# Audio tower on eight cores: g1 in the splits of the frames, and the small rows by one broadcast transfer

### What does this kernel compute?

```python
h = layer_norm(frames, g1, b1, 1e-6) @ W + b     # frames: 23 of 1024 per sequence
h = layer_norm(h, g2, b2, 1e-6)                  # 512 wide
h = h + attention(norm(h), Wq, bq, Wk, bk, Wv, bv, Wo, bo)   # 16 heads, 4 groups, rope, causal
h = h + ffn(norm(h), pweight, nweight, exps, ...)            # weight from 4 bits, 512 to 512
```

### Which lines change?

g1 is no longer a pass of its own: the high part is a scaled copy straight from PSUM, and the low part one operation that multiplies and subtracts, both now per block of 128 features since the scale is one value per partition. The SBUF tile for the scaled frames is gone. The three rows g2, b2 and bo come by one broadcast transfer of 768 KB in the SyncE queue; the two spreading products, their transfer and their copy are gone. Wo comes as four transfers over all 128 partitions each, instead of four over 32 partitions each, and its split waits for half of them. Three warm-up products run instead of one. The calls on each engine are put in another order: among others, the first unit of the feed-forward weights and the broadcast now come ahead of Wqkv, and the splits of Wqkv on VectorE come later. (Warm-up products multiply a tile of ones into a bank that is overwritten later.)

```diff
-WARM_UPS = 1
+WARM_UPS = 3
...
+        def turned_block(j, k):
+            t, m = TILES[j]
+            return x_bank[j][k // HALF][:, k % HALF * P:k % HALF * P + m], slice(t, t + m)
...
-            def load_output_bias():
-                sp.dma_start(bo_all, rows_in[2 * HID:3 * HID].partition_broadcast(P)).then_inc(bo_here, 16)
+            def load_row_vectors():
+                sp.dma_start(rows_all[:].rearrange("p a n -> p (a n)"), rows_in.partition_broadcast(P)).then_inc(rows_here, 16)
...
             def load_wo():
                 sp.wait_ge(wqkv_lo_s, WQKV_PIECES)
-                for g in range(GROUPS):
-                    sp.dma_start(wo_raw[quadrant(g)], Wo[g * P:(g + 1) * P].rearrange("(e d) n -> d e n", d=HEAD)).then_inc(wo_here[g], 16)
+                by_head = Wo.rearrange("(g e d) n -> e g d n", e=PER, d=HEAD)
+                for e in range(PER):
+                    sp.dma_start(wo_raw[:, e, :], by_head[e]).then_inc(wo_here[e], 16)
...
             load_rows(0)
             load_w(0)
             load_w(1)
-            load_b()
             load_rows(1)
             load_w(2)
             load_tables()
+            load_w(3)
+            load_b()
+            load_w(4)
             load_rows(2)
-            load_w(3)
-            load_w(4)
             load_gates()
+            load_unit(0)
+            load_row_vectors()
             load_wqkv(0)
             load_wqkv(1)
+            load_unit(1)
             load_wqkv(2)
-            load_unit(0)
-            load_unit(1)
             load_unit(2)
             load_wo()
...
-            def spread_row(r):
-                pe.wait_ge(ident_set, 1)
-                pe.wait_ge(rows_here, 16)
-                bank = wide[:, 2 + r, :]
-                nc.tensor.matmul(bank, ident[:, r:r + 1].broadcast_to([P, P]), rows_raw, start=True, stop=True).then_inc(rows_spread, 1)
...
             x_turn(0, 0)
             x_turn(0, 1)
+            fold_turn(0)
             turn_qkv_bias()
-            spread_row(0)
-            spread_row(1)
             x_product(0, 0)
...
             def x_high(j, i):
-                act.wait_ge(x_scaled, 2 * j + i + 1)
-                nc.scalar.activation(x_half(x_hi, j, i), scaled_half(j, i), ACT.Copy).then_inc(x_hi_s, 1)
+                act.wait_ge(columns_here, 16)
+                act.wait_ge(x_turned, 2 * j + i + 1)
+                for k in range(i * HALF, (i + 1) * HALF):
+                    src, at = turned_block(j, k)
+                    mm = nc.scalar.activation(x_hi[:, k, at], src, ACT.Copy, scale=extra[:, k, 0:1])
+                mm.then_inc(x_hi_s, 1)
...
-            def rows_evacuate():
-                act.wait_ge(rows_spread, 2)
-                nc.scalar.activation(rows_all[:, 0:2, :], wide[:, 2:4, :], ACT.Copy).then_inc(rows_out, 1)
...
-            def x_scale(j, i):
-                m = TILES[j][1]
-                dve.wait_ge(columns_here, 16)
-                dve.wait_ge(x_turned, 2 * j + i + 1)
...
-                nc.vector.tensor_tensor(scaled_half(j, i), src, g1, ALU.mult).then_inc(x_scaled, 1)
-
             def x_low(j, i):
                 dve.wait_ge(x_hi_s, 2 * j + i + 1)
-                split_low(x_half(x_lo, j, i), scaled_half(j, i), x_half(x_hi, j, i)).then_inc(x_lo_s, 1)
+                for k in range(i * HALF, (i + 1) * HALF):
+                    src, at = turned_block(j, k)
+                    nc.vector.scalar_tensor_tensor(out=x_lo[:, k, at], in0=src, scalar=extra[:, k, 0:1],
+                                                   in1=x_hi[:, k, at].bitcast(F32), op0=ALU.mult, op1=ALU.subtract).then_inc(x_lo_s, 1)
...
             def y_centre(j):
                 m = TILES[j][1]
-                dve.wait_ge(rows_out, 1)
+                dve.wait_ge(rows_here, 16)
```

More of the change, by code:

```diff
@@ L187, in audio_tower @@
         wo_here = [sem(f"wo_here{g}") for g in range(GROUPS)]
-        (columns_here, gates_here, rows_here, bo_here, qkv_bias_here, tables_here, out_stored) = map(sem, (
-            "columns_here", "gates_here", "rows_here", "bo_here", "qkv_bias_here", "tables_here", "out_stored"))
-        x_turned, x_scaled, x_hi_s, x_lo_s = map(sem, ("x_turned", "x_scaled", "x_hi_s", "x_lo_s"))
+        (columns_here, gates_here, rows_here, qkv_bias_here, tables_here, out_stored) = map(sem, (
+            "columns_here", "gates_here", "rows_here", "qkv_bias_here", "tables_here", "out_stored"))
+        x_turned, x_hi_s, x_lo_s = map(sem, ("x_turned", "x_hi_s", "x_lo_s"))
         extra_hi_s, extra_lo_s, w_hi_s, y_acc = map(sem, ("extra_hi_s", "extra_lo_s", "w_hi_s", "y_acc"))
@@ L403, in x_turn @@
                 if (j, i) == (1, 0):
-                    pe.wait_ge(x_scaled, 1)
+                    pe.wait_ge(x_lo_s, HALF)
                 elif (j, i) == (2, 1):
-                    pe.wait_ge(x_scaled, 3)
+                    pe.wait_ge(x_lo_s, KX + HALF)
                 for k in range(HALF):
@@ L416, in x_product @@
                     pe.wait_ge(extra_lo_s, 1)
[L417 to L421, removed]
+                pe.wait_ge(x_lo_s, KX * j + k + 1)
                 w_split(pe, k)
@@ L431, in fold_turn @@
                 pe.wait_ge(fold_root, j + 1)
-                pe.wait_ge(rows_out, 1)
                 if j:
@@ L465, in project @@
                     pe.wait_ge(bias_on_set, 1)
-                    pe.wait_ge(x_scaled, 2 * NT - 1)
+                    pe.wait_ge(x_lo_s, NT * KX - HALF)
                 elif j == 1:
@@ L588, in unit_product @@
                 if u == 0:
-                    pe.wait_ge(x_scaled, 2 * NT)
+                    pe.wait_ge(x_lo_s, NT * KX)
                 elif u >= 2:
@@ L614, in _ @@
             x_product(0, 1)
-            fold_turn(0)
             x_product(0, 2)
+            x_product(1, 0)
+            x_product(1, 1)
+            x_product(0, 3)
+            turn_angles()
+            x_product(0, 4)
             x_turn(2, 0)
             x_turn(2, 1)
[L619 to L622, removed]
             x_product(0, 5)
@@ L627, in _ @@
             x_product(1, 3)
-            x_product(2, 0)
[L629 to L634, removed]
+            x_product(1, 4)
+            y_fold(0)
+            fold_turn(1)
+            x_product(1, 5)
+            x_product(1, 6)
+            x_product(2, 0)
             x_product(1, 7)
+            y_fold(1)
             turn_f_bias()
-            y_fold(1)
             x_product(2, 1)
@@ L643, in _ @@
             x_product(2, 6)
+            h_turn(0)
             fold_turn(2)
-            h_turn(0)
+            unit_product(0)
             x_product(2, 7)
             y_fold(2)
+            unit_product(1)
             project(0, 0)
+            h_turn(1)
             project(0, 1)
-            h_turn(1)
-            unit_product(0)
-            unit_product(1)
             project(1, 0)
             k_turn(0)
+            project(1, 1)
             q_turn(0)
-            project(1, 1)
+            unit_product(2)
             h_turn(2)
@@ L664, in _ @@
             k_turn(2)
-            unit_product(2)
+            unit_product(3)
             q_turn(2)
-            unit_product(3)
             values(0)
@@ L672, in _ @@
             unit_product(4)
-            unit_product(5)
             wo_tile(0)
             values(2)
-            unit_product(6)
+            unit_product(5)
             values(3)
@@ L680, in _ @@
             f_turn(0)
+            unit_product(6)
             unit_product(7)
@@ L810, in wo_high @@
             def wo_high(i):
-                for g in range(GROUPS):
-                    act.wait_ge(wo_here[g], 16)
+                for e in range(PER // 2 * i, PER // 2 * (i + 1)):
+                    act.wait_ge(wo_here[e], 16)
                 act.wait_ge(y_acc, NT)
@@ L840, in _ @@
             load_qkv_bias()
-            load_row_vectors()
+            extra_high()
+            x_high(0, 0)
+            w_high(0)
             bias_high()
-            extra_high()
-            w_high(0)
-            x_high(0, 0)
             x_high(0, 1)
-            b_high()
[L848 to L855, removed]
+            w_high(1)
+            w_high(2)
+            x_high(1, 0)
+            w_high(3)
+            w_high(4)
+            x_high(1, 1)
+            w_high(5)
+            coef_high(0)
+            b_high()
             w_high(6)
-            coef_high(0)
             w_high(7)
             x_high(2, 0)
+            gate_tanhs()
             x_high(2, 1)
-            ident_high()
+            angles_evacuate()
+            sums_high()
+            f_bias_high()
+            coef_high(1)
+            unit_tanhs(0, 0)
             wqkv_high(0)
[L863 to L866, removed]
+            unit_tanhs(0, 1)
+            h_normalise(0)
             wqkv_high(1)
-            gate_tanhs()
-            wqkv_high(2)
-            h_normalise(0)
             coef_high(2)
             h_high(0)
-            unit_tanhs(0, 0)
-            unit_tanhs(0, 1)
             unit_tanhs(1, 0)
```

(130 more changed lines are left out.)

30 lines of the change are left out of this document (7 added, 23 removed).

### What does the profiler show before the change?

One profiled execution on the slowest core, in us unless ns is written; L12 is line 12 of the kernel. 1 busy time (PEld: TensorE's weight loads), 2 busy tenths in 40 slices (PEclk: granted clock), 3 DMA queues, 4 the chain that ended last, 5 costly groups with the idle time before them and its releaser, 6 DMA issues.

```text
span 91.4 us, 2033 instructions; the slowest of 8 cores (88.5 to 91.4 us)
## 1 busy us (share of the span) xinstructions
PE 81.1 (89%) x708; PEld 60.1 (66%) x708; DVE 68.9 (75%) x163; ACT 49.7 (54%) x80; POOL 30.0 (33%) x60
## 2 busy tenths in 40 slices
PE   5317999998999997999996899999998999899980
PEld 2016548875667864995994699557573787578970
DVE  0016999899899999998895998788988755946330
ACT  0503846898508238965059993959693833832000
POOL 6700253250873542043350304502079702100000
PEclk9999999999999999999999999999999999999999
DMA  2799899970989739259999915859239000002041
GB/s 25 193 228 212 241 325 318 278 243 12 278 262 366 247 50 320 89 104 247 229 308 274 316 56 162 309 98 329 71 110 371 4 0 0 0 0 79 29 172 57
DMA packets 13718, 16.03 MB, mean 175 GB/s; under 512 B 1079, under 2 KB 11431, under 8 KB 13708
## 3 DMA queue, kind: packets, MB, share of 16 engines
q1 hardware_dynamic: 13416, 15.87, 59.2%
q10 hardware_dynamic: 292, 0.03, 0.3%
HBM read 14.96 MB, written 0.75 MB: 172 GB/s over the span
## 4 chain that ended last, share of the span: by engine, by line
PE 53%; DVE 21%; ACT 9%; DMA 8%; issue 4%; POOL 1%; ACTq 0%; DVEq 0%; POOLq 0%
DMA qkv_bias<-in_qkv_bias 8%; PE s_bank L368 5%; PE s_bank L370 5%; PE s_bank L369 5%; PE wide L370 5%; PE wide L369 5%; PE wide L368 5%; DVE stats L1070 4%; PE unit_bank L595 4%; DVE wqkv_lo L1128 4%; PE wide L388 4%; PE s_bank L525 3%; ACT norm L704 2%; DVE h L1206 2%; PE wide L541 2%
## 5 line engine op out<-in xcount | busy, mean ns | idle before, releaser
L368 PE MATMUL s_bank<-weights,acts 128*128 128x512 f32 (+1 forms) x24 | 11.0, 458 | 0.2 <-DVE weights L1128 0.2
L370 PE MATMUL s_bank<-weights,acts 128*128 128x512 f32 (+1 forms) x24 | 9.7, 404 | 0.0
L369 PE MATMUL s_bank<-weights,acts 128*128 128x512 f32 (+1 forms) x24 | 9.7, 403 | 0.0
L368 PE MATMUL wide<-weights,acts 128*128 128x512 f32 (+2 forms) x24 | 8.6, 360 | 0.0
L370 PE MATMUL wide<-weights,acts 128*128 128x512 f32 (+2 forms) x24 | 8.6, 357 | 0.0
L369 PE MATMUL wide<-weights,acts 128*128 128x512 f32 (+2 forms) x24 | 8.5, 356 | 0.0
L949 POOL TENSOR_TENSOR q_stage<-row_stage,with_sin 128x256 f32<-128x256 f32 (+1 forms) x6 | 4.4, 736 | 11.4 <-DVE with_sin L1254 11.4
L369 PE MATMUL wide<-wqkv_lo,hT_hi 128*128 128x384 f32 (+1 forms) x24 | 8.1, 337 | 0.0
L370 PE MATMUL wide<-wqkv_hi,hT_lo 128*128 128x384 f32 (+1 forms) x24 | 8.1, 337 | 0.0
L368 PE MATMUL wide<-wqkv_hi,hT_hi 128*128 128x384 f32 (+1 forms) x24 | 8.1, 336 | 0.0
L1070 DVE BATCH_NORM_STATS2 stats<-row_stage 128x6 f32<-128x512 f32 (+1 forms) x6 | 3.8, 678 | 4.2 <-DMA row_stage<-in_x_rows 4.2
(11 more groups left out here) (180 smaller groups left out, 217.3 us busy)
## 6 DMA issues: line engine op xcount, KB each, us to landing
unit_stage<-in_ffn_units SPq DMA_DIRECT2D x2, 1024.0 KB, 9.4
q_stage<-in_ffn_units SPq DMA_DIRECT2D x2, 1024.0 KB, 8.2
row_stage<-in_ffn_units SPq DMA_DIRECT2D x2, 1024.0 KB, 5.9
w_stage<-in_ffn_units SPq DMA_DIRECT2D x2, 1024.0 KB, 7.7
w_stage<-in_W SPq DMA_DIRECT2D x3, 512.0 KB, 11.4
w_stage<-in_Wqkv SPq DMA_DIRECT2D x3, 512.0 KB, 5.2
row_stage<-in_x_rows SPq DMA_DIRECT2D x2, 512.0 KB, 8.3
w_stage<-in_Wo SPq DMA_DIRECT2D x4, 256.0 KB, 5.9
```

The costliest lines, as they stand in the source:

```text
L368: nc.tensor.matmul(bank, lh, rh, start=first, stop=False)
L369: nc.tensor.matmul(bank, lh, rl, start=False, stop=False)
L370: return nc.tensor.matmul(bank, ll, rh, start=False, stop=last)
```

### How long did it take before?

| what | value |
|---|---|
| time, median of 3 runs | 94.21 us (93.21 to 95.1) |
| profiled execution, its own time | 93.32 us |
| its span on the slowest core | 91.4 us (cores 88.5 to 91.4) |
| TensorE busy | 81.1 us (89%), 708 products |
| VectorE busy | 68.9 us (75%), 163 instructions |
| ScalarE busy | 49.7 us (54%), 80 instructions |
| GpSimd busy | 30.0 us (33%) |
| chain that ended last | TensorE 53%, VectorE 21%, ScalarE 9%, DMA 8%, issue 4% |
| moved by DMA | 16.03 MB, mean 175 GB/s |

### What did the forecast say?

The prediction took the kernel, where the change acts, as bound by TensorE and its inputs, with VectorE full from 25 us on. It summed 94.2 - 1.6 - 1.0 - 0.4 = 91.2 us, range 88.8 to 94.0.

### Faster or slower?

| what | before | after |
|---|---|---|
| time, median | 93.98 us (93.21 to 95.1, 4 runs) | 105.03 us (103.53 to 105.65, 4 runs) |
| profiled execution, its own time | 93.32 us | 103.53 us |
| its span, slowest core | 91.4 us | 101.7 us (cores 96.9 to 101.7) |
| TensorE busy / not busy | 81.1 / 10.3 us | 86.3 / 15.4 us |
| VectorE busy | 68.9 us | 68.7 us |

The kernel is slower, by some 11 us. The line on TensorE splits the span's 10.3 us: it stood 5.1 us longer, and was busy 5.2 us longer.

A forecast was written before the change was run, and what follows sets the result against it.

The forecast's parts named there:

- The step that failed: Loading Wo over all partitions was taken to lie off the path, so it got no time in the sum.
- the terms it did add up: Gains of 1.6 us before the first product, perhaps 1.0 from VectorE after 25 us, 0.4 from products not waiting for scaled frames.
- The warm-up products: The two further warm-up products were taken to lie off the path, with no time in the sum.
- The first step: At the head, without the products spreading g2 and b2, the first product starts near 11.4 us instead of 13.03: 1.6 us gained.
- The second step: Frames: six scalings leave VectorE (about 3.9 us), low parts become 24 small subtractions (6.5 against 3.9 us): some 1.3 us net gain.
- the 1.0 and 0.4 us: From 25 us on, VectorE is full, so its gain perhaps saves 1 us; products not waiting for scaled frames save 0.4 us.
- The sum of 3 us: Whole kernel: 1.6, 1.0 and 0.4 us taken from 94.2 us, giving 91.2 us.
- The way to the other side: Broadcast and 1024 KB unit ahead of Wqkv delay it near 5.5 us; projections wait, about 96 us; slower by over 2%: 0.10.

### Why was the prediction wrong?

The forecast was 91.2 us, in a range of 88.8 to 94.0 us, and faster; the kernel took 105.03 us. The step that failed is the one that set the loading of Wo at nothing; the terms it did add up, 1.6, 1.0 and 0.4 us, did not reach the end either.

**The main cause is the loading of Wo, which the prediction set aside as lying off the path, without a reason or a price.** Each new transfer of Wo (256 KB) has an outermost dimension of 4, and only about 4 of the 16 DMA engines worked in it: a busy share of 0.26 at 102 GB/s. With the old form, whose outermost dimension is 32, the share was 0.6 to 1.06 at 187 to 250 GB/s. With the old transfers put back alone, the changed kernel took 98.24 us, 6.8 us less (7.6 less by the lowest runs, 95.97 against 103.53). With the new transfers put into the kernel before alone, it took 101.19 us instead of 94.06, 7.1 us more. The two agree, and make up about two thirds of the 11 us. That the transfers cost it is shown; that the outermost dimension is what makes them slow is read from the share.

**How it reached the end.** ScalarE had the second half of Wo's split ahead of the first tile's queries, and TensorE waited 8.0 us for those, from 47.5 to 55.4 us, against 0.9 us before. With that half moved later the time was still 103.04 us: the 3 MB of feed-forward units queued behind Wo came late instead, and ScalarE waited 3.5 us for the first of them. The first product with Wo stood at 65.9 us in the kernel before, well behind the loading, so by its use Wo was off the path. But its splits stand in the fixed orders of two engines and its bytes ahead of others' in one queue, and both were to be looked at. The last 3 us before ScalarE's start (50.4 to 53.4 us) are more than 102 GB/s account for, and stay open.

**The stall was paid twice.** From 49.7 to 59.9 us TensorE's granted clock was 0.5, and 4.5 us of that were work: some 2.2 us lost, an estimate from half speed. From about 63 us it was 0.81 to the end on this core; a pass of 128x512 took 0.26 us where it had taken 0.23. Lower clocks, not more work, are the 5.2 us that TensorE was busy longer. The half clock followed the long stall on every core of all four kernels with the new Wo transfers; the 0.81 is not shown to follow from it. It stood on cores 0, 1, 6 and 7, which ended at 100.3 to 101.7 us, and cores 2 to 5, at full clock from 66 us on, still ended at 96.9 to 101.2 us. The kernel before with the new Wo transfers lost its 7.1 us without it. The warm-up products are innocent of the loss: with one instead of three the kernel took 104.75 us, as the prediction had them off the path.

**The first step, 1.6 us from the missing spreads, was right.** The first product came at 10.0 us on the profiled core, not at the 11.4 us forecast, against 13.0 us before; over all eight cores it came 1.3 us sooner in the median (11.0 to 9.7 us).

**The second step, about 1.3 us of VectorE time from the scalings, was right in size and not in what it buys.** Six scalings (3.85 us) and six wide low parts (3.89 us) became 24 small operations of 6.6 us in all, 1.1 us less. ScalarE's six wide copies (3.6 us) became 24 small ones of 6.8 us, 3.2 us more where 2.6 were forecast, and it had room. But the 1.0 and 0.4 us that the sum took from this in time are in no stage: see the next step.

**The sum of 3 us was gone before the middle of the kernel.** The second normalisation of the first tile started 1.0 us sooner in the median of the cores (25.2 against 26.2 us), and the first projection 1.0 us later (36.3 against 35.2 us). Between the two every core took 9.0 us before and 10.7 to 11.6 us after the change. 1.2 us of that is a split of Wqkv on VectorE, moved behind the normalisation; the rest is not traced. All kernels with the new orders of work start the first projection at a median of 36.3 to 37.6 us, the two with the old orders at 34.9 and 35.2 us. A lead in one stage was counted as a lead at the end, with orders of work that had all been changed.

**The rest of the loss, about 4 us (2.9 by the lowest runs), is not settled.** It is what remains with the old Wo transfers put back. Three things are seen in it. The first projection is 2.4 us late in the median (37.6 us). The slowest two cores waited 1.6 and 1.8 us for the broadcast. And they waited 1.5 and 1.7 us for the last slots of V behind a unit of 1 MB (3.0 us on one core with Wo's split moved later too), with half clock behind that. With units and slots queued as before no core waited for V, and the kernel took 100.27 us and not less. So the queue order of V's slots alone does not explain the rest, and no run here took it away.

**The way to the other side was wrong as the main cause, but not idle.** As the way to a slower kernel (near 96 us, with a chance of 0.10 for slower) the prediction named the broadcast and a unit of 1 MB ahead of Wqkv. Its 5.5 us for them were a loose sum: at its 312 GB/s, 512 KB and the unit are 5.0 us, the whole 768 KB and the unit 5.9. Wqkv took 12.9 us to land against 5.2 us (medians), and a second unit stood ahead of its last piece, which the prediction did not count. On the profiled core ScalarE waited only 0.2 us for it. On core 2 VectorE waited 2.1 us for the broadcast before the second normalisation, and ScalarE 1.6 us for Wqkv, and that core's first projection was the latest, at 37.9 us. The mechanism held on single cores, of which the slowest sets the time. What it costs at the end was not measured, as no run put the broadcast and the units back behind Wqkv.

### What carries over to other kernels?

A transfer's shape in the source matrix counts as well as the partitions it writes. Look at the outermost dimension of its access pattern, and read the DMA share over the transfer: a share stuck near 0.26 is four engines out of 16. A load that is used late is off the path only if nothing that is used early stands behind it, in its queue or in the order of the engine that takes it up. Where a stall appears, count with it the lower clock of TensorE behind it. And compare a stage over all cores of both kernels: here the slowest core of one against the slowest of the other showed the first projection 0.7 us sooner, and the medians of the eight show it 1.0 us later.

### What did the runs show of the hardware?

- An idle stretch of about 3 us on TensorE (one core, 69 to 72 us, waiting for V) was followed by a granted clock of 0.50 (1.2 GHz) from about 70.7 to 77.5 us; the 8 us of the changed kernel by 0.50 from 49.7 to 59.9 us, which began 2.2 us into the stretch and lasted 4.5 us behind it.
- The same idle stretch of 2.1 us behind the warm-up products (7.0 to 9.1 us on core 6 of the changed kernel) was followed by a clock of 0.50 there, from about 8.7 to 12 us, and by none on cores 0, 1, 2 and 4, whose clock read 1.00 throughout.
- A third level came up: 0.81 from about 63 us to the end, on cores 0, 1, 6 and 7 of the changed kernel, while cores 2 to 5 had 1.00 from 66 to 89 us. With one warm-up product it was cores 2 to 5, and with units and slots queued as before cores 0 and 1 (from 62 us). In the profiled executions of the kernel before and of the other four it did not show. What brings it on stays open.
- Transfers with an outermost dimension of 4 kept the DMA share at 0.26 to 0.30 and moved 102 to 109 GB/s, some 25 GB/s for each of four engines.
- Small VectorE operations of 0.33 to 0.34 us each on PSUM overlap: four in a row take 1.05 to 1.13 us.
- With the old Wo transfers and the split of Wo moved later, the cores of one execution differed by 6.7 us (89.0 to 95.7 us), and in the kernel before by 2.9 us. The two latest had waited 3.0 and 2.6 us for a small transfer queued behind 1 MB.
